# Graph attention and a 30-step feed-forward loop: the loop's start rows made in the attention stage and loaded into the state

## What was changed

- ScalarE writes (x1 - mean) * rstd * 100 of each graph in the attention stage, from x1 in SBUF, as an activation with scale and bias per row; DVE computes the bias, -mean times the scale, in one small instruction per graph. GpSimd no longer copies the means.
- SyncE stores these rows to a second tensor, xn_scratch, and loads them into the state: eight units before the first batch, and later each unit as soon as its last transposition and statistics are done. x1 is still stored and loaded for the output sum.
- The buffers of x1 in the attention (xres) go from 2 to 4 and lie in the second half of x1_sb, as does the new ring xn of 2.
- The last update of a unit in a batch goes to a tile of its own, y_end, on the bytes of hn; DVE's output sum reads it from there. DVE normalises nothing in the loop.

```diff
@@ -105,7 +106,6 @@
         c_bc = sb("c_bc", [P, C])
         xin = sb("xin", [P, 2, NB, C])
-        xres = sb("xres", [P, 2, NB, C])
         g_st = sb("g_st", [P, 2, NB, 6])
         g_mv = sb("g_mv", [P, 2, NB, 2])
         g_ve = sb("g_ve", [P, 2, NB])
...
@@ -127,14 +127,15 @@
         x_ve = sb("x_ve", [P, 2, NB])
         x_rs = sb("x_rs", [P, 2, NB])
-        x_mv = sb("x_mv", [P, HALVES, 2])
-        x_rstd = sb("x_rstd", [P, HALVES])
+        x_rg = sb("x_rg", [P, 2, NB])
+        x_off = sb("x_off", [P, 2, NB])
         x1_sb = sb("x1_sb", [P, 2, UNITS, UF])
         st = sb("st", [P, UNITS, UT, 3])
         ve = sb("ve", [P, UNITS, UT])
         rstd = sb("rstd", [P, UNITS, UT])
         state = sb("state", [P, UNITS, UF])
+        y_end = hn[:, :, :, :].rearrange("p r i c -> p (r i c)")
         flat = state[:, :, :].rearrange("p u f -> p (u f)")
         Q = UNITS * UF // 4
...
@@ -142,6 +143,10 @@
         ER = 4
         em = x1_sb[:, 0].rearrange("p u f -> p (u f)")[:, 0:ER * HEADS * N].rearrange(
             "p (r h n) -> p r h n", r=ER, h=HEADS)
+        xres = x1_sb[:, 1].rearrange("p u f -> p (u f)")[:, 2 * NB * C:(2 + XR) * NB * C].rearrange(
+            "p (r i c) -> p r i c", r=XR, i=NB)
+        xn = x1_sb[:, 1].rearrange("p u f -> p (u f)")[:, 0:2 * NB * C].rearrange(
+            "p (r i c) -> p r i c", r=2, i=NB)
         ets = flat[:, 2 * Q:3 * Q].rearrange("p (r h i n) -> p r h i n", r=2, h=HEADS, i=NB)
         att = flat[:, 3 * Q:4 * Q].rearrange("p (g i c) -> p g i c", g=GBODY, i=NB)
         TR = 4
...
@@ -260,31 +267,45 @@
                     sp.sem_inc(passed["sp"], 1)
                     sp.dma_start(xin[:, r], graph(x, k, g)).then_inc(s_xin[r], 16)
                 if live(0):
-                    g, r = j, j % 2
-                    freed(sp, s_xmv, k * GBODY + g - 1)
+                    g, r = j, j % XR
+                    freed(sp, s_xn, k * GBODY + g - XR + 1)
                     sp.sem_inc(passed["sp"], 1)
-                    freed(sp, s_x1st[r], 16 * (2 * k + g // 2))
+                    freed(sp, s_x1st[r], 16 * (k + g // XR))
                     sp.sem_inc(passed["sp"], 1)
                     sp.dma_start(xres[:, r], graph(x, k, g)).then_inc(s_xres[r], 16)
                 if live(1):
-                    g, r = j - 1, (j - 1) % 2
+                    g, r = j - 1, (j - 1) % XR
                     sp.wait_ge(s_x1, k * GBODY + g + 1)
                     sp.sem_inc(passed["sp"], 1)
                     sp.dma_start(graph(x1, k, g), xres[:, r]).then_inc(s_x1st[r], 16)
-
-            scan_slots(sp, B, GBODY, (-7, 0, 1), slot, peeled=2)
+                if live(3):
+                    g, r = j - 3, (j - 3) % 2
+                    sp.wait_ge(s_xn, k * GBODY + g + 1)
+                    sp.sem_inc(passed["sp"], 1)
+                    sp.dma_start(graph(xn_d, k, g), xn[:, r]).then_inc(s_xnst[r], 16)
+
+            scan_slots(sp, B, GBODY, (-7, 0, 1, 3), slot, peeled=2)
+            for r in range(XR):
+                sp.wait_ge(s_x1st[r], 16 * (B // XR))
             for r in range(2):
-                sp.wait_ge(s_x1st[r], 16 * (B // 2))
-            for b in range(BATCHES + 1):
-                if b < BATCHES:
+                sp.wait_ge(s_xnst[r], 16 * (B // 2))
+            for u in range(UNITS):
+                sp.dma_start(state[:, u].rearrange("p (t c) -> p t c", t=UT), unit(xn_d, 0, u)).then_inc(f_n[u], 16)
+            for b in range(BATCHES):
+                for u in range(UNITS):
+                    if b >= 2:
+                        sp.wait_ge(f_st[u], 16 * (b - 1))
+                    sp.dma_start(tiles(x1_sb, b % 2, u), unit(x1, b, u)).then_inc(f_ld[b % 2][u], 16)
+                if b + 1 < BATCHES:
                     for u in range(UNITS):
-                        if b >= 2:
-                            sp.wait_ge(f_st[u], 16 * (b - 1))
-                        sp.dma_start(tiles(x1_sb, b % 2, u), unit(x1, b, u)).then_inc(f_ld[b % 2][u], 16)
-                if b >= 1:
-                    for u in range(UNITS):
-                        sp.wait_ge(f_out, (b - 1) * UNITS + u + 1)
-                        sp.dma_start(unit(out, b - 1, u), tiles(x1_sb, (b - 1) % 2, u)).then_inc(f_st[u], 16)
+                        m = ((b + 1) * STEPS - 1) * UNITS + u
+                        sp.wait_ge(f_tp, m + 1)
+                        sp.wait_ge(f_bn, m + 1)
+                        sp.dma_start(state[:, u].rearrange("p (t c) -> p t c", t=UT),
+                                     unit(xn_d, b + 1, u)).then_inc(f_n[u], 16)
+                for u in range(UNITS):
+                    sp.wait_ge(f_out, b * UNITS + u + 1)
+                    sp.dma_start(unit(out, b, u), tiles(x1_sb, b % 2, u)).then_inc(f_st[u], 16)
             for u in range(UNITS):
                 sp.wait_ge(f_st[u], 16 * BATCHES)
...
@@ -324,7 +345,7 @@
                     g = (j - 8) // 2
                     r = g % 2
                     pool.wait_ge(s_el, k * GBODY + g + 1)
-                    nc.gpsimd.tensor_tensor(xres[:, r], xres[:, r], att[:, g % GBODY], ALU.add).then_inc(s_x1, 1)
+                    nc.gpsimd.tensor_tensor(xres[:, g % XR], xres[:, g % XR], att[:, g % GBODY], ALU.add).then_inc(s_x1, 1)
                 if live(-8) and j % 2 == 0:
                     g = (j + 8) // 2
...
@@ -340,21 +361,21 @@
                     g = (j - 7) // 2
                     r = g % 2
                     pool.wait_ge(s_neg, k * GBODY + g + 1)
-                    pool.wait_ge(s_xres[r], 16 * (2 * k + g // 2 + 1))
-                    nc.gpsimd.tensor_tensor(xres[:, r], xres[:, r], neg[:, r], ALU.add).then_inc(s_el, 1)
+                    pool.wait_ge(s_xres[g % XR], 16 * (k + g // XR + 1))
+                    nc.gpsimd.tensor_tensor(xres[:, g % XR], xres[:, g % XR], neg[:, r], ALU.add).then_inc(s_el, 1)
                 if live(9) and j % 2 == 1:
                     g = (j - 9) // 2
                     r = g % 2
                     pool.wait_ge(s_xmv, k * GBODY + g + 1)
-                    nc.gpsimd.tensor_copy(x_mv[:, bass.ds(k * HBODY + 2 * g, NB)], x_mv2[:, r]).then_inc(s_xmc, 1)
                     nc.gpsimd.tensor_tensor(x_ve[:, r], x_mv2[:, r, :, 1], eps_t[:, 0:NB],
                                             ALU.add).then_inc(s_xve, 1)
                     pool.wait_ge(s_xve, k * GBODY + g + 1)
                     nc.gpsimd.tensor_tensor(x_rs[:, r], x_ve[:, r], exponent[:, 0:NB],
                                             ALU.pow).then_inc(s_xrs, 1)
                     pool.wait_ge(s_xrs, k * GBODY + g + 1)
-                    nc.gpsimd.tensor_tensor(x_rstd[:, bass.ds(k * HBODY + 2 * g, NB)], x_rs[:, r],
+                    freed(pool, s_xn, k * GBODY + g - 1)
+                    nc.gpsimd.tensor_tensor(x_rg[:, r], x_rs[:, r],
                                             gain_t[:, 0:NB], ALU.mult).then_inc(s_xrg, 1)
             scan_slots(pool, HALVES, HBODY, (-8, -2, 7, 8, 9), slot, peeled=2)
...
@@ -580,7 +601,18 @@
                     nc.scalar.activation(neg[:, r], att[:, g % GBODY], ACT.Exp)
                     nc.scalar.activation(att[:, g % GBODY], att[:, g % GBODY], ACT.Relu).then_inc(s_ex, 1)
-            scan_slots(act, HALVES, HBODY, (-6, -4, -3, 0, 2, 5), slot, peeled=2)
+                if live(11) and j % 2 == 1:
+
+                    g = (j - 11) // 2
+                    r = g % 2
+                    act.wait_ge(s_xof, k * GBODY + g + 1)
+                    freed(act, s_xnst[r], 16 * (2 * k + g // 2))
+                    for i in range(NB):
+                        last_op = nc.scalar.activation(xn[:, r, i], xres[:, g % XR, i], ACT.Identity,
+                                                       bias=x_off[:, r, i:i + 1], scale=x_rg[:, r, i:i + 1])
+                    last_op.then_inc(s_xn, 1)
+
+            scan_slots(act, HALVES, HBODY, (-6, -4, -3, 0, 2, 5, 11), slot, peeled=2)
             def slot(k, j, live):
                 m0 = k * UNITS
...
@@ -736,8 +768,16 @@
                     dve.wait_ge(s_x1, g0 + g + 1)
                     freed(dve, s_xmv, g0 + g - 1)
                     for i in range(NB):
-                        last = V.bn_stats(x_st[:, r, i], xres[:, r, i])
+                        last = V.bn_stats(x_st[:, r, i], xres[:, g % XR, i])
                     last.then_inc(s_xbn, 1)
+                if live(10) and j % 2 == 0:
+
+                    g = (j - 10) // 2
+                    r = g % 2
+                    dve.wait_ge(s_xrg, g0 + g + 1)
+                    freed(dve, s_xn, g0 + g - 1)
+                    V.scalar_tensor_tensor(x_off[:, r], x_mv2[:, r, :, 0], -1.0, x_rg[:, r], ALU.mult,
+                                           ALU.mult).then_inc(s_xof, 1)
                 if live(-8) and j % 2 == 0:
                     g = (j + 8) // 2
...
@@ -767,23 +807,13 @@
                     r = g % 2
                     dve.wait_ge(s_xbn, g0 + g + 1)
                     freed(dve, s_xve, g0 + g - 1)
```

(61 more changed lines are left out.)

## What the kernel has to compute

```python
# x: (64, 256, 256) f32
x = x + gnn(layernorm(x), adj, W, a)   # 4 heads: masked softmax of leaky_relu(s_src + s_dst), times Wh, then elu
x = x + ffn(layernorm(x), ln_w, ln_b, W, b)

def ffn(h, ln_w, ln_b, W, b):          # 30 times
    h = h + 0.01 * tanh(h)
    h = h * sigmoid(h)
    h = layernorm(h) * ln_w + ln_b
    h = h @ W.T + b
```

## Where the time went without the edit

| what | before |
|---|---|
| median of 3 runs | 4581.24 us |
| profiled execution, its own time | 4581.57 us |
| its span | 4579.8 us |
| PE, DVE, ACT, POOL busy over the span | 4382.3, 4403.5, 3625.5, 3677.0 us |
| first normalising instruction (L784); first update (L813) of the loop | 783.05; 811.35 us |
| L784: busy in 780 to 806, in 1690 to 1770, in 2640 to 2740, in 3600 to 3700 | 20.40, 19.08, 19.23, 16.98 us |
| load of one unit of x1, store of one unit of the output, 512 KB each, median to landing | 8.7, 2.9 us |
| L698, a SCALAR_TENSOR_TENSOR of DVE on 128x4, mean | 149 ns |

### Profiler output for the unedited kernel

One profiled execution on the slowest core, in us unless ns is written; L12 is line 12 of the kernel. 1 busy time (PEld: TensorE's weight loads), 2 busy tenths in 40 slices (PEclk: granted clock), 3 DMA queues, 4 the chain that ended last, 5 costly groups with the idle time before them and its releaser, 6 DMA issues.

```text
span 4579.8 us, 107029 instructions
## 1 busy us (share of the span) xinstructions
PE 4382.3 (96%) x36300; PEld 4268.9 (93%) x36300; DVE 4403.5 (96%) x9464; ACT 3625.5 (79%) x5378; POOL 3677.0 (80%) x2704
## 2 busy tenths in 40 slices
PE   7898897999999998999999989999999899999998
PEld 6777786999999998999999989999999899999998
DVE  7999998999999999999999999999999999999999
ACT  5777775788888876888888868888888688888886
POOL 4676665788888886888888868888888688888886
PEclk9999997999999999999999999999999899999999
DMA  1222223000000001000000020000000100000001
GB/s 57 70 69 69 72 69 112 9 0 0 0 0 0 0 9 64 0 0 0 0 0 0 0 73 0 0 0 0 0 0 0 37 0 0 0 0 0 0 0 37
DMA packets 87702, 85.51 MB, mean 19 GB/s; under 512 B 4720, under 2 KB 87536, under 8 KB 87664
## 3 DMA queue, kind: packets, MB, share of 16 engines
q1 hardware_dynamic: 87664, 85.08, 5.9%
HBM read 51.51 MB, written 33.55 MB: 19 GB/s over the span
## 4 chain that ended last, share of the span: by engine, by line
PE 81%; DVE 11%; issue 6%; POOL 1%; DVEq 1%; ACT 0%; DMA 0%; SPq 0%; POOLq 0%; ACTq 0%
PE ps L488 57%; PE ps L506 19%; PE ps L519 3%; DVE x_sb L678 3%; DVE nmx L703 1%; DVE x_st L739 1%; PE ps L435 1%; DVE g_st L748 1%; DVE hn L723 1%; DVE mxl L698 1%; DVE state L813 1%; DVE state L784 1%; DVE neg L731 0%; PE ps L470 0%; DVE st L803 0%
## 5 line engine op out<-in xcount | busy, mean ns | idle before, releaser
L379 POOL TENSOR_TENSOR state<-state,th 128x1024 f32<-128x1024 f32 x960 | 2313.3, 2410 | 499.7 <-ACT th L613 499.7
L488 PE MATMUL ps<-w_hi,g_hi 128*128 128x256 f32 x7680 | 2230.3, 290 | 2.8 <-DVE g_lo L793 2.8
L488 PE MATMUL ps<-w_lo,g_hi 128*128 128x256 f32 x7680 | 2144.8, 279 | 0.0
L488 PE MATMUL ps<-w_hi,g_lo 128*128 128x256 f32 x7680 | 2141.7, 279 | 0.0
L813 DVE SCALAR_TENSOR_TENSOR state<-ps,rstd,c_bc 128x256 f32<-128x256 f32 x3840 | 1585.8, 476 | 122.8 <-POOL rstd L372 112.1
L593 ACT ACTIVATE g_hi<-ps 128x1024 fp32r<-128x1024 f32 x960 | 988.7, 1030 | 699.2 <-PE ps L506 699.2
L488 PEld LDWEIGHTS ps<-w_hi,g_hi 128*128 128x128 f32 x7680 | 1455.7, 190 | 3.2 <-DVE g_lo L793 3.2
L488 PEld LDWEIGHTS ps<-w_lo,g_hi 128*128 128x128 f32 x7680 | 1458.1, 190 | 0.0
L488 PEld LDWEIGHTS ps<-w_hi,g_lo 128*128 128x128 f32 x7680 | 1453.6, 189 | 0.0
L803 DVE BATCH_NORM_STATS2 st<-state 128x6 f32<-128x512 f32 x1920 | 1256.5, 697 | 0.0
L506 PE MATMUL ps<-ident,state 128*128 128x128 f32 x7680 | 1017.8, 276 | 91.9 <-issue 56.0
(11 more groups left out here) (81 smaller groups left out, 2847.5 us busy)
## 6 DMA issues: line engine op xcount, KB each, us to landing
xin<-in_x SPq DMA_DIRECT2D x64, 256.0 KB, 2.7
xres<-in_x SPq DMA_DIRECT2D x64, 256.0 KB, 2.6
x_scratch<-xres SPq DMA_DIRECT2D x64, 256.0 KB, 2.2
x_sb<-x_scratch SPq DMA_DIRECT2D x32, 512.0 KB, 8.7
out<-x_sb SPq DMA_DIRECT2D x32, 512.0 KB, 2.9
gw<-in_L_gnn_W SPq DMA_DIRECT2D x1, 256.0 KB, 2.6
a_bc<-in_L_gnn_a SPq DMA_DIRECT2D x1, 256.0 KB, 4.0
adj_i<-in_adj SPq DMA_DIRECT2D x1, 256.0 KB, 4.3
```

What stands on the lines that cost most here:

```text
L379: nc.gpsimd.tensor_tensor(state[:, u], state[:, u], th[:, j % TR], ALU.add).then_inc(f_u, 1)
L488: last = nc.tensor.matmul(ps[:, q + t // 2, t % 2 * C:(t % 2 + 1) * C], g[:, r, t, c], w[:, c], start=(n == 0), stop=(n == len(parts) - 1))
```

## Timing with the edit

The edit cost 0.92% of the run time.

The changed kernel takes 4623.42 us (median of 4 runs, 4621.71 to 4624.04) against 4581.66 us for the kernel before in the same comparison: ratio 1.0092, 95% interval 1.0075 to 1.011. It is slower by some 42 us where 56 us less were forecast.

What follows compares the result with a forecast made beforehand. It took DVE to bound the attention and the changes of batch, and PE the rest of the loop. Its sum was 4581.2 - 57.6 (changes of batch) - 5 (entry) + 6 (attention) = 4525 us, range 4508 to 4546.

Steps and rivals of the forecast that it cites:

- The changes of batch: Three changes of batch in the loop: without normalisation on DVE, each takes 39.8 us, 19.2 less; 57.6 less for three.
- no wait for the reloads: At changes of batch: 512 KB reloads can start about 8 us ahead, a unit is stored in 2.9 us; no wait.
- late reloads: Reloads landing 8.7 us apart: 24 units cost 3.8 us more each, 91 us, giving 4616 us; slower by over 0.2%: 0.04.
- The entry to the loop: Before the loop's first update: DVE's normalising, 20.40 us, goes and the way in grows; 5 us gained.
- its way in: At the loop's entry: ScalarE's two instructions and a store waiting for them make it an estimated 4 us longer.
- The attention: DVE-bound attention stage: one small new DVE instruction per graph, 64 x 0.15 = 10 us at most, 6 likely.
- ScalarE's share: In the attention: two ScalarE instructions of roughly 0.4 us per graph, 50 us in all, taken in by idle time.
- The steady loop: Loop outside changes of batch: PE bounds it at 3.83 us a unit; the sum has no term for it.

## Looking back

### Why the prediction was wrong

The forecast was 4525 us, with 4508 to 4546 as its range; the kernel takes 4623.42 against 4581.66 (ratio 1.0092, interval 1.0075 to 1.011). Two of its terms were right to the microsecond and two were not.

**The changes of batch: right.** The forecast took the normalisation off DVE at the three changes of batch and read what remains from the last step of the last batch, 39.8 us for eight units instead of 59.0. The trace after has 39.65 us: 58.3 us gained in all, against 57.6 forecast. The forecast expected no wait for the reloads because a unit is stored in 2.9 us, the time of a store and not of a load; the reloads of the state land 3.7 us after issue there and no one waits for them, so the way in which the forecast feared a slower kernel, late reloads, is not the way in which it came.

**The entry to the loop: right in the sum.** From the last row statistics to the first update it takes 29.0 us instead of 33.7: 4.7 gained, 5 forecast. The forecast had its way in, through ScalarE's two instructions and the store, 4 us longer; up to the first tanh it became 2.3 us longer. From there to the first update it became 7.0 us shorter, where the forecast needs 9. It gave no working for the 5 us, and its two parts missed by about 2 us each and cancelled, so the close agreement is in part luck. (It also calls 783.05 us the first load; that is the first normalising instruction.)

**The attention: the step that failed.** The forecast priced DVE's one new instruction per graph (two numbers per row, -mean times the scale) by a like one of 149 ns, at most 10 us in all, likely 6. The attention became 76.0 us longer, and this one instruction's wait beside GpSimd is the main cause of the outcome. It took 1.03 us in the mean, seven times its model. It reads two tiles in SBUF, and in the trace it lasts until GpSimd's instruction beside it ends (511.90 to 513.12 us, GpSimd's addition 511.84 to 513.10; 61 of 64 did so); where GpSimd was idle it took 0.123 us. With a reciprocal in its place, which reads one tile and leaves the offset out of the loop's start rows, it took 0.128 us, the attention was 49.8 us shorter and the kernel took 4570.81 us, less than the kernel before (ratio 0.9968, interval 0.9956 to 0.9981). Put alone into the kernel before, the two-input instruction made the attention 60.8 us longer and the kernel 4641.88 us against 4584.61 (ratio 1.0124, interval 1.0107 to 1.014). The row of 149 ns, that of the maximum instruction mxl, was no fair price: it was a two-input instruction too, but one that never started beside one of GpSimd's large instructions from 200 to 700 us (33 of 88 started 0.02 to 0.07 us ahead of one). The same instruction took 0.654 us in the mean after the change, where GpSimd's started first for 29 of 78. The rows to price from were those of the small instructions that did wait in the kernel before, 0.61 and 0.67 us in the mean for 128x4, in a stage where DVE has no idle time; 64 times 0.61 is 39 us already.

The Trainium skill, page "SBUF — State Buffer", section "Who interferes with whom", states that a VectorE instruction with two SBUF inputs contends with a GpSimd instruction that reads SBUF, that one with at most one SBUF input outside the two-port modes does not, and that the order of issue decides who blocks. By that rule the two-input instruction and the reciprocal come out as they did, 1.03 against 0.128 us, and the trace agrees also on the order: mxl took 0.15 us where it started first and 1.4 to 1.6 us where it started 0.21 us or more after GpSimd's products. Having one input is not enough by itself: the negation nmx, with one, took 0.613 us in the mean and up to 1.234 in the kernel before. In which mode it ran no row here shows.

**ScalarE's share: right in kind.** Its two instructions took 0.584 us each in the mean, where 0.4 was estimated, and its idle time took them in: with them in place and the two-input instruction gone, DVE was busy 499.19 of 500 us, so it sat idle for 0.8 us and hardly waited for ScalarE.

**The steady loop: a term the forecast did not have.** It took the loop's steps to be untouched, as no instruction in them changes. A unit's step became 0.029 us longer, about 28 us of the 29.4 that the loop lost outside the changes of batch. The change removes tiles allocated ahead of the loop's, and so moves g_hi and g_lo, which PE loads as weights, from an address 64 over a multiple of 128 bytes to a multiple of 128. With unused tiles that put the loop's tiles back, the changed kernel took 4597.40 us (ratio 1.0024) with steps of 3.827 us instead of 3.856. In the kernel before, moving g_hi and g_lo alone by 64 bytes made the steps 3.857 us and the kernel 4615.33 us against 4583.98 (ratio 1.0067, interval 1.0051 to 1.0084).

The sum as measured in the spans, attention, entry, changes of batch and the rest of the loop: 76.0 - 4.7 - 58.3 + 29.4 = 42.4 us. Of the 76.0 us, 60.8 come with the two-input instruction when it is put in alone; taken out for the reciprocal it gives back 49.8, and 58 with an estimated 8.2 us for the reciprocal's own time (64 x 0.128). The other 15 to 18 go with the wait of the maximum instruction mxl. A small GpSimd instruction put where the removed copy had been did not bring them back (4633.64 us, ratio 1.0108), and what moved the order of the two engines was not settled.

### What to carry to other kernels

Where DVE bounds a stage and GpSimd works beside it, price a new DVE instruction by what like ones wait behind GpSimd and not by their shortest row. Even for two elements another form can be worth nearly a microsecond each time, as the reciprocal showed; look in the trace whether the very operation waits, since one with a single SBUF input (nmx) waited here as well. A change that removes or adds a tile moves all tiles behind it: before the cause of a small difference is sought in the instructions, run the kernel with unused tiles that keep the addresses (here 28 us came of them).

### What the runs showed of the hardware that was not expected

- The place of two tiles of 16 KB per row within 128 bytes changes the pace of PE. With g_hi and g_lo 64 bytes over a multiple of 128 the products of 256 columns start 114 ns apart in the median, with both at a multiple 119, at the same granted clock of 1.00; with these two tiles moved alone the kernel differs by 0.67% (0.51 to 0.84). Which of the two tiles does it was not tried, nor whether it lies in their reading as weights: the engines that write them use the same addresses, and one of the 33 matmuls of a unit reads g_hi as its moving side.
- A DVE instruction on two numbers per row took between 0.123 and 1.233 us in one execution. The time a wait costs moves between instructions: with the two-input instruction alone added to the kernel before, about half of its cost stood in another small instruction behind it (rnorm, 128x4), 0.916 instead of 0.666 us, twice per graph.
- Which engine starts first, by as little as 0.06 us, goes with whether the maximum instruction mxl takes 0.15 us or 1.4 to 1.7. The order comes back from graph to graph: of the mxl from 200 to 700 us none was long in the kernel before and 29 of 78 after. Not all of that is lost time, as the instructions behind a long mxl wait less (a graph lost about 0.3 us by it, +1.01 - 0.40 - 0.32).
- Operations differ in this. A RECIPROCAL on DVE with one SBUF input never waited (all 128 of the kernel before took under 0.45 us, 63 of them started beside a large GpSimd instruction), a TENSOR_SCALAR with one (nmx) took over 0.45 us in all 63 such cases.
